# Where logit differences are subtracted, how attention weights are spread, and the order of a short round

## The edit

`make_difference` moves unchanged from the GpSimd stream to the VectorE stream: differences 0 and 1 before the last group of products, and the others between the compare and pick steps of the rounds. `spread` issues one DMA for each of the unit's two heads, 64 partitions each, in place of one DMA over both. In the short round product 4 comes before the selection of the second token half, and ScalarE evicts product 4 before it takes that selection's maximum.

```diff
--- before.py
+++ after.py
@@ -254,8 +254,9 @@
         if j >= 2:
             e.wait_ge(p2_ok, j - 1)
         s, r = j // 16, 2 * (j % 16)
-        e.dma_start(out=abuf[:, j % 2, :],
-                    in_=scr_h[s, r:r + 2, :].unsqueeze(1).broadcast_to((2, 64, 2048))).then_inc(ab_in[j % 2], 16)
+        for head in range(2):
+            e.dma_start(out=abuf[64 * head:64 * head + 64, j % 2, :],
+                        in_=scr_h[s, r + head:r + head + 1, :].broadcast_to((64, 2048))).then_inc(ab_in[j % 2], 16)
 
     def store_weights(e, s):
         e.wait_ge(a_ok, s + 1)
@@ -442,9 +443,9 @@
             product_5(r)
             product_7(r)
             product_3(r)
+            product_4(r)
             e.wait_ge(c11_ok, r + 1)
             select(oc, 1, 1, sB)
-            product_4(r)
 
         def long_round(oc, p):
             r = 4 * oc + p
@@ -628,9 +629,9 @@
             snap_u2(r)
             snap_s5(r)
             snap_u3(r)
+            evict_c21(r)
             if p == 0:
                 base_max(oc, 1)
-            evict_c21(r)
         gate(7, 0)
         gate(7, 1)
 
@@ -709,7 +710,7 @@
         def weigh_values(j, where):
 
             c, n = j // 4, j % 4
-            e.wait_ge(ab_in[j % 2], 16 * (j // 2 + 1))
+            e.wait_ge(ab_in[j % 2], 32 * (j // 2 + 1))
             e.wait_ge(qkv_out, qkv_unit(c, 2, 3) + 1)
             if j:
                 e.wait_ge(t1_ok, j)
@@ -724,6 +725,18 @@
             e.wait_ge(t1_ok, j + 1)
             e.tensor_tensor(out=attnT[:, c, n * 512:(n + 1) * 512], in0=T1[where][:, 0:512],
                             in1=T1[where][:, 512:1024], op=ALU.add).then_inc(av_ok, 1)
+
+        def make_difference(d):
+
+            oc, n = d // 7, d % 7 + 1
+            if d < 4:
+                e.wait_ge(qkv_pe, qkv_unit((20 + d) // 3, (20 + d) % 3, 3) + 1)
+            else:
+                e.wait_ge(sel_pe, sel_step((d - 4) // 7, (d - 4) % 7 + 1, 1))
+            e.wait_ge(base_in, 16 * (oc + 1))
+            e.wait_ge(st_in[d % 2], 16 * (d // 2 + 1))
+            e.tensor_tensor(out=difference(d).rearrange("p k o -> p (k o)"), in0=stage[:, d % 2, :],
+                            in1=stage[:, 2, :], op=ALU.subtract).then_inc(diff_ok, 1)
 
         def combine(r):
 
@@ -858,6 +871,8 @@
                 weigh_values(j, 0)
             if c == 7:
                 combine(0)
+                make_difference(0)
+                make_difference(1)
             for j in range(4 * c, 4 * c + 4):
                 products(j)
         softmax_head(1)
@@ -867,6 +882,7 @@
             add_c11(r)
             if r == 0:
                 softmax_tail(1)
+                make_difference(2)
             if p == 0:
                 base_mask(oc, 0)
                 combine(r + 1)
@@ -879,17 +895,22 @@
                 base_mask(oc, 1)
                 if units:
                     weigh_values(units[1], 1)
+                make_difference(oc * 7 + 3)
                 pick(oc, 1, 0)
                 pick(oc, 1, 1)
             else:
                 compare(oc, 2 * p, 0, sD)
                 pick(oc, 2 * p, 0)
+                if p < 3 or oc + 1 < NC:
+                    make_difference(oc * 7 + 2 * p + 2)
                 compare(oc, 2 * p, 1, sB)
                 add_c12(r)
                 pick(oc, 2 * p, 1)
                 if r + 1 < NROUND:
                     combine(r + 1)
                 add_c22(r)
+                if p == 1 or oc + 1 < NC:
+                    make_difference(oc * 7 + 2 * p + 3)
                 compare(oc, 2 * p + 1, 0, sD)
                 if len(units) > 1:
                     weigh_values(units[0], 1)
@@ -907,18 +928,6 @@
         def load_weight(i):
             e.dma_start(out=weight(i).rearrange("p k o -> p (k o)"),
                         in_=w_h[i]).then_inc(w_in[home(i)], 16)
-
-        def make_difference(d):
-
-            oc, n = d // 7, d % 7 + 1
-            if d < 4:
-                e.wait_ge(qkv_pe, qkv_unit((20 + d) // 3, (20 + d) % 3, 3) + 1)
-            else:
-                e.wait_ge(sel_pe, sel_step((d - 4) // 7, (d - 4) % 7 + 1, 1))
-            e.wait_ge(base_in, 16 * (oc + 1))
-            e.wait_ge(st_in[d % 2], 16 * (d // 2 + 1))
-            e.tensor_tensor(out=difference(d).rearrange("p k o -> p (k o)"), in0=stage[:, d % 2, :],
-                            in1=stage[:, 2, :], op=ALU.subtract).then_inc(diff_ok, 1)
 
         e.memset(eps_t[:], 1e-5).then_inc(const_ok, 1)
         e.memset(ident[:], 0.0).then_inc(const_ok, 1)
@@ -939,17 +948,7 @@
         for i in range(24, 28):
             e.wait_ge(qkv_pe, qkv_unit((i - NRING) // 3, (i - NRING) % 3, 3) + 1)
             load_weight(i)
-        make_difference(0)
-        make_difference(1)
-        make_difference(2)
         for r in range(NROUND):
-            oc, p = r // 4, r % 4
-            if p == 3:
-                if oc + 1 < NC:
-                    make_difference((oc + 1) * 7)
-            elif r:
-                make_difference(oc * 7 + 2 * p + 1)
-                make_difference(oc * 7 + 2 * p + 2)
             e.wait_ge(p4_pe, r + 1)
             load_weight(28 + 2 * r)
             load_weight(29 + 2 * r)
```

## What the kernel has to compute

```python
xn = layernorm(x)                                   # x: (4, 4096, 1024)
# attention over the 4 positions
q, k, v = split(xn @ Wqkv.T + bqkv)
attn = softmax(mask + scale * einsum('bnd,bmd->bnm', q, k))
s = einsum('bnm,bmd->bnd', attn, v) @ Wproj.T + bproj
# experts: 8 logits and 8 components for each of 1024 output channels
logits = (einsum('bsi,ki->bsk', xn, sel_w) + sel_b).reshape(b, s, 1024, 8)
hard = one_hot(argmax(softmax(logits)), 8)
comp = einsum('bsi,noi->bsno', xn, comp_w) + comp_b
f = einsum('bsno,bson->bso', comp, hard)            # forward value of the mask
out = x + s * silu(f)
```

## Where the time went without the edit

| what | before |
|---|---|
| time, median of 3 (lowest, highest) | 1183.58 us (1183.0, 1184.16) |
| profiled execution: own time, span of its slowest core | 1186.14 us, 1184.6 us |
| busy: TensorE, VectorE, ScalarE, GpSimd | 1036.9, 825.7, 290.7, 193.3 us |
| mean granted TensorE clock | 0.958 |
| chain that ended last: spread weights (DMA abuf<-scr) | 16% of the span |
| attention stage ends, first product of the expert loop starts | 297.09 us |
| TensorE busy, VectorE busy, from 900 to 1000 us (no attention left) | 98.17, 72.59 us |
| VectorE busy from 600 to 700 us (attention units inside the loop) | 81.51 us |
| TensorE on channel group 4 of query, key and value | 135.96 to 158.42 us |
| one unit of weigh_values, three operations | 1.22 + 1.23 + 0.69 us |
| products (L682), each of 32 | 1.22 us |
| difference on GpSimd (L920), median of 56 | 2.37 us |
| float32 subtraction-sized operation on VectorE (L833, an addition), 128x1024 | 1.22 us |
| stage<-ws, 512 KB, median from issue to landing | 4.9 us |
| spread, 512 KB, 32 of them | two in flight at most |

### Profiler output for the unedited kernel

How to read it: one execution, slowest core, us unless ns; L and a number is a source line. 1 busy time by engine, 2 the same in 40 slices (tenths; PEclk the granted TensorE clock), 3 DMA queues, 4 the chain that set the end, 5 groups by cost and what they waited for, 6 DMA issues and landing times.

```text
span 1184.6 us, 14300 instructions; the slowest of 8 cores (1175.0 to 1184.6 us)
## 1 busy us (share of the span) xinstructions
PE 1036.9 (88%) x4768; PEld 463.1 (39%) x4864; DVE 825.7 (70%) x799; ACT 290.7 (25%) x325; POOL 193.3 (16%) x163
## 2 busy tenths in 40 slices
PE   3898981764999989988997998799899999999998
PEld 2442430221444434433443443344344444444443
DVE  5635224354787978788787779777877687677676
ACT  4642430211322231231223122221321321232100
POOL 1010000010211221232112111222211231112100
PEclk9998995977999999999999999899999999999999
DMA  9641231212241233234214313322321232222298
GB/s 246 166 63 18 39 74 53 72 53 81 68 132 36 72 94 84 44 101 112 64 33 118 100 36 78 95 77 56 87 72 36 54 88 72 54 54 72 30 280 276
DMA packets 35479, 101.94 MB, mean 86 GB/s; under 512 B 4560, under 2 KB 4688, under 8 KB 35408
## 3 DMA queue, kind: packets, MB, share of 16 engines
q1 hardware_dynamic: 21584, 75.85, 19.7%
q0 software_dynamic: 13824, 25.17, 14.0%
HBM read 117.52 MB, written 8.65 MB: 107 GB/s over the span
## 4 chain that ended last, share of the span: by engine, by line
PE 60%; DMA 19%; DVE 13%; issue 6%; ACT 1%; DVEq 1%; SPq 0%; POOL 0%; ACTq 0%; POOLq 0%
PE slot L360 26%; PE slot L378 22%; DMA abuf<-scr 16%; PE slot L338 8%; PE slot L487 5%; DVE Fg L718 3%; DVE Fg L722 2%; DMA stage<-ws 2%; DVE mask L803 2%; DVE Fg L818 1%; DVE P2q L718 1%; DVE Cb L772 1%; DVE Cb L758 1%; DMA xt<-x 1%; PE slot L349 0%
## 5 line engine op out<-in xcount | busy, mean ns | idle before, releaser
L360 PE MATMUL slot<-xnT,ring 128*128 128x512 bf16 x1760 | 410.4, 385 | 20.2 <-DVE Cb L758 18.6
L360 PEld LDWEIGHTS slot<-xnT,ring 128*128 128x128 bf16 x1792 | 176.9, 99 | 237.2 <-issue 31.6
L803 DVE SCALAR_TENSOR_TENSOR mask<-slot,bd,Mx 128x1024 uint16<-128x1024 f32 x96 | 122.9, 1280 | 107.3 <-PE slot L360 107.1
L338 PE MATMUL slot<-xnT,ring 128*128 128x512 bf16 x749 | 182.4, 397 | 9.8 <-DVE xnT L659 8.5
L908 POOL DMA_DIRECT2D ring<-w x96 | 52.9, 555 | 834.1 <-PE slot L378 624.6
L378 PE MATMUL slot<-Tx,comb 128*128 128x512 bf16 x753 | 173.8, 379 | 0.8
L818 DVE COPY_PREDICATED Fg<-mask,Cb 128x1024 bf16<-128x1024 uint16 x112 | 157.0, 1425 | 7.4 <-DVE Cb L772 4.1
L920 POOL TENSOR_TENSOR ring<-stage 128x1024 bf16<-128x1024 f32 x56 | 139.3, 2506 | 96.0 <-DMA stage<-ws 62.7
L378 PE MATMUL slot<-xnT,ring 128*128 128x512 bf16 x499 | 114.9, 379 | 11.9 <-ACT Cb L581 10.8
L338 PEld LDWEIGHTS slot<-xnT,ring 128*128 128x128 bf16 x768 | 74.3, 101 | 105.3 <-issue 30.2
L378 PEld LDWEIGHTS slot<-Tx,comb 128*128 128x128 bf16 x768 | 75.2, 98 | 90.6
(11 more groups left out here) (68 smaller groups left out, 720.4 us busy)
## 6 DMA issues: line engine op xcount, KB each, us to landing
stage<-ws SPq DMA_DIRECT2D x64, 512.0 KB, 4.9
ring<-w POOLq DMA_DIRECT2D x96, 256.0 KB, 5.0
abuf<-scr SPq DMA_DIRECT2D x32, 512.0 KB
xt<-x SPq DMA_DIRECT2D x16, 512.0 KB, 9.4
stage<-xf SPq DMA_DIRECT2D x16, 512.0 KB, 6.3
out<-Tx SPq DMA_DIRECT2D x16, 512.0 KB, 5.5
scr<-Aw SPq DMA_DIRECT2D x4, 32.0 KB, 2.0
scr<-Fg SPq DMA_DIRECT2D x4, 32.0 KB, 2.8
```

The costliest lines, as they stand in the source:

```text
L338: mm = e.matmul(qkv_bank(u), weight(i)[:, k, :], xnT[:, k, tb * 512:(tb + 1) * 512], start=(k == 0), stop=(k == KC - 1))
L360: mm = e.matmul(ps[:, q * 512:(q + 1) * 512], difference(d)[:, k, :], xnT[:, k, tok:tok + 512], start=(k == 0), stop=(k == KC - 1))
L803: e.scalar_tensor_tensor(out=mask[:, h, :], in0=ps[:], scalar=bd[:, col:col + 1], in1=Mx[:, h, :], op0=ALU.add, op1=ALU.is_gt).then_inc(ma ...
```

## Timing with the edit

The kernel now needs 10.2% less time.

The changed kernel takes 1063.0 us (median; 1062.0 to 1065.6), the kernel before 1183.9 us beside it: ratio 0.8985, 95% interval 0.8964 to 0.9006, 121 us faster.

What follows compares the result with a forecast made beforehand. TensorE was taken to bound the expert loop, and slow spreads feeding VectorE to hold up attention before it. 1183.6 - 68 (attention) - 46 (loop) = about 1070 us, range 1057 to 1093 us.

Steps and rivals of the forecast that it cites:

- Attention stage: Before the expert loop: with quicker spreads three more channel groups end at about 226 us, not 297.1; gain 68 us.
- the 3 us: Attention: TensorE waits that may be left although 4 units and 4 products, 18 us, fit in 22.5 us.
- a DMA share of 24%: Attention, before the change: DMA engines 24% busy at 66 GB/s, as if each spread ran on two of sixteen engines.
- Expert loop: Loop: waits of 42.1 us and about 12 us at lower clock go, 8 us of waits left for VectorE; gain 46 us.
- about 12 us of lower clock: Expert loop: time at the lower clock behind the 42.1 us of waits, expected to go with them.
- the 8 us of new waits: Expert loop: waits allowed because VectorE gets 56 subtractions of about 1.2 us, 69 us in all.
- The wait once in each short round: Expert loop: TensorE waits of 10.8 us, expected to go with product 4 placed ahead of the selection.
- The rival of the prediction: Smaller spreads land no sooner, 69 us of subtractions delay masks some 3 us an output block: about 1200 us; slower 0.03.
- The sum: Whole kernel: 1183.6 less 68 for attention and 46 for the loop, about 1070 us.

## Afterwards

### Why the prediction was right, and where its sizes were off

**The main cause.** The DMA that brings attention weights back from device memory, 512 KB a unit, was slow because its source pattern began with a dimension of 2 (the two heads). A unit came every 10 us, 52 GB/s, with VectorE and then TensorE waiting behind it. Cutting it into one DMA a head makes the leading dimension 64, and this alone took the kernel from 1182.8 to 1096.7 us, 86 of the 121 us. That it is the shape and not the number of DMAs is shown: two DMAs a unit, each written with a leading 2, took 1183.8 us, and with a leading 4 they took 1091.8 us, a unit every 6.4 us. The Trainium skill says the same in "DMA: Bandwidth & Descriptors", Why a DMA increments its semaphore by 16 and not by 1: the number of DMA engines is set by the slowest dimension of each pattern that is not 1, and is the largest up to 16 that divides both. By that page the DMAs with a leading 2 from one queue also share the same two engines. The periods agree with both, 10.0 us for a unit as two such DMAs and 10.0 us as one; the engines themselves no row here tells apart.

**Attention stage: right in kind, a little small.** The prediction held that VectorE and TensorE had room and only the spread stood in the way, so that the stage would end near 226 us at full clock, and took 3 us off for waits that would stay. It ended at 224.6 us instead of 297.1: 72.5 us gained for 68 forecast. About 65 us were waits for score products (70.9 before, 6.1 after); the other 8 us are nearly all clock. Before, the granted clock was 0.77 from 150 to 297 us, where TensorE kept stopping, and TensorE was busy 80.9 us; after, it was 1.00, with 73.8 us busy for the same work. In place of the 3 us, waits of under 1 us stayed.

**One reading behind it was weak.** The prediction took a DMA share of 24% as a sign that a spread used two of sixteen engines. Two of sixteen are 12.5%. The share, read from 165.8 to 225 us, includes the weight loads: with no spread running, from 100 to 150 us, it was 20% with six loads in 50 us, so three loads in 59.2 us make about 8%, and by this estimate some 16% is left for the spreads, near 12.5% and no proof of it. The better evidence was the period of a unit and the 2 in front of the pattern, beside a load of the same size that lands in 4.9 us.

**Expert loop: right in kind, mis-sized.** The forecast was 46 us: 42.1 us of waits and about 12 us of lower clock behind them gained, 8 us of new waits lost. Measured were 52.7 us (826.3 to 773.6). The waits went, and 10.6 us beside them: some 7 us in which TensorE was busy longer for the same work (780.5 us before, 773.6 after), the rest short gaps. The term that missed is the 8 us of new waits for 56 subtractions on VectorE: there were none. TensorE doesn't wait once in the loop, with VectorE 88.5% busy while values are weighed. The subtractions cost 1.22 us each, 68.1 us in all (69 were reckoned), but VectorE's total fell by 6 us, since in the kernel before its other operations were 74 us longer. With the subtractions put back on GpSimd, and nothing else, the kernel took 1086.2 us, 23 us more, and VectorE lost 49 us to longer operations. The wait once in each short round, eight times and 10.8 us in all, was read rightly: with the old order put back the kernel took 1075.3 us and TensorE waited 10.8 us there.

**The worth of a part depends on the others.** From the kernel before, the quick spread gives 86 us (23 of them in the loop), the new short round then 10.5 us, and the subtractions on VectorE 23.2 us. With the slow spread left in place, the other two together give 8 us (1174.9 us, 0.7%) instead of 34: VectorE loses in longer waits for spreads (39.4 us in the loop) and stage loads (14.1 us) what it gains. The rival of the prediction, that 69 us of subtractions on a VectorE that still waits for spreads make a kernel of about 1200 us, was too pessimistic. With the subtractions on VectorE and one slow spread a unit the kernel came out at 1174.9 us, and with two smaller spreads that land no sooner than the one, as the rival had it, at 1183.8 us, the time of the kernel before.

**At the end 4.6 us were lost in the profiled execution, which was not foreseen.** The slowest core took 65.8 us from the first matmul of the projection on, for 61.2 before. Its last additions wait 13.3 us for their residual loads, against none on the slowest core before:

```profile
DVE Tx L846 <- DMA stage<-xf: 13.3, 11, 2.7
```

Little of this can be laid to the change. Two cores show it (12.9 and 13.3 us of such waits); the other six end in 62.3 to 62.6 us, one of them with 9.1 us of such waits. Two cores of the kernel before have such waits too, 9.8 and 10.5 us, and end in 61.7 and 61.4 us. The profiled execution was also the slowest of four, and in the other three no core took more than 1061.7 us. Why the loads are late on some cores was not tried.

**The sum came close in part by luck.** Attention gave 4.5 us and the loop 6.7 us more than forecast, and the end took 4.6 us back: 120.6 us between the profiled spans for the 114 us that were forecast.

### What to carry to other kernels

Look at the leading dimension of a DMA's access pattern before its size. A broadcast over two heads written as (2, 64, 2048) ran at 52 GB/s, and one DMA a head made the kernel 7% faster; where one transfer has a period far above the landing time of another of the same size, compare the patterns. Work on GpSimd beside a busy VectorE is not free even where nobody waits for its result: look at what VectorE's operations lose next to it. The totals alone spoke against the move (49 us lost with the new short round, 68 us of work on VectorE), and it still gained 23 us: a multiply was 4.9 us late at once, and TensorE waited at the end of that chain in five output blocks, while the work on VectorE came in pieces of 1.22 us and made TensorE wait nowhere. Repair the slowest feeder first, as the value of the other parts went from 8 to 34 us once it was gone.

### What the runs showed of the hardware

- With the subtractions on GpSimd, two of them back to back (4.66 us) held a VectorE multiply with two bfloat16 operands from on-chip memory for their whole length: 6.15 us instead of 1.22. The comparison that reads one operand from PSUM and one from on-chip memory kept its mean (1.281 us beside GpSimd's subtractions, 1.280 us without). The Trainium skill describes this in "SBUF — State Buffer", Who interferes with whom, as an exclusive lock on a shared port pair, which a VectorE instruction with at most one SBUF input, outside the two-port modes, does not need; these two groups agree with it.
- Doubling the leading dimension from 2 to 4 took a unit from 10.0 to 6.4 us, not to 5. A spread is issued only once the multiply has freed its buffer, and a part of that round trip may be what stays; this was not tested.
- In the changed kernel the granted clock was 1.00, the level of 2.4 GHz, in every stretch from 150 to 1000 us, with TensorE busy nearly all the time. In the kernel before it was 0.74 on average from 165.8 to 225 us, where TensorE was busy 29.7 of 59.2 us and had stood for up to 29.2 us at a time, and 0.97 to 1.00 in stretches of the loop.
